# Four-layer graph network on one core: softmax stages written out instead of looped, and two finishing phases split by fifths

## The diff under test

`written_out` takes the same stages and lags as `steps` and emits all 208 steps one after the other, with constants in place of registers in addresses and waits; both softmax stages use it on SyncE, VectorE, TensorE and ScalarE. In `finish_softmax` the last projection, the layer norm and the store of the node table go by fifths of the nodes, each fifth's norm behind its projection. In `finish_mean` the second projection of a fifth is issued behind the first projection of the next, and ScalarE's and VectorE's work is put in the order that goes with it.

```diff
--- before.py
+++ after.py
@@ -517,6 +517,13 @@
             if not (isinstance(c, int) and c < ago):
                 eng.wait_ge(sem, c * each + (1 - ago) * each)
 
+        def written_out(n, *stages):
+
+            for s in range(n + max(lag for lag, _ in stages)):
+                for lag, stage in stages:
+                    if 0 <= s - lag < n:
+                        stage(s - lag, (s - lag) % SLOTS, (s - lag) // SLOTS)
+
         def softmax_edges(layer):
 
 
@@ -605,7 +612,7 @@
                                 sp.dma_start(part_b[h * D:(h + 1) * D, b, :],
                                              row(part, c + h * STEPS).broadcast_to([D, W])).then_inc(got_mask[b], 16)
 
-                        steps(sp, STEPS, (1, load))
+                        written_out(STEPS, (1, load))
                         for b in range(SLOTS):
                             sp.wait_ge(put[b], 32 * (STEPS // SLOTS))
                             sp.wait_ge(put_top[b], 16 * (STEPS // SLOTS))
@@ -704,9 +711,9 @@
                                                  initial=sums[:, 1 - q, 1, W - 1:W], op0=ALU.mult, op1=ALU.add).then_inc(summed, 1)
 
                         if rel:
-                            steps(dve, STEPS, (0, own_values), (3, segment_sums), (2, maxima))
+                            written_out(STEPS, (0, own_values), (3, segment_sums), (2, maxima))
                         else:
-                            steps(dve, STEPS, (0, put_in_bins), (2, segment_sums), (1, maxima))
+                            written_out(STEPS, (0, put_in_bins), (2, segment_sums), (1, maxima))
 
                         step = stepper(dve, m_step)
                         top_a = top[0:D, END, W:W + 1]
@@ -782,9 +789,9 @@
                             mm.then_inc(back, 1)
 
                         if rel:
-                            steps(pe, STEPS, (0, v_columns), (1, score_columns), (3, to_rows))
+                            written_out(STEPS, (0, v_columns), (1, score_columns), (3, to_rows))
                         else:
-                            steps(pe, STEPS, (0, to_columns), (1, count), (2, to_rows))
+                            written_out(STEPS, (0, to_columns), (1, count), (2, to_rows))
 
                     @block.scalar
                     def _(act):
@@ -828,9 +835,9 @@
                                 act.dma_start(edge_rows(scan_out, c + h * STEPS), out_e[:, b, h, :, :]).then_inc(put[b], 16)
 
                         if rel:
-                            steps(act, STEPS, (0, widen), (1, move), (2, exps), (3, copy_out), (4, store))
+                            written_out(STEPS, (0, widen), (1, move), (2, exps), (3, copy_out), (4, store))
                         else:
-                            steps(act, STEPS, (0, move), (1, exps), (2, copy_out), (3, store))
+                            written_out(STEPS, (0, move), (1, exps), (2, copy_out), (3, store))
                         act.wait_ge(parted, 1)
                         a.activation(apart[:, 0:2], apart[:, 0:2], ACT.Exp).then_inc(powered, 1)
 
@@ -1489,7 +1496,8 @@
                 def ring(g):
                     return slice(g % DEEP * COLS, (g % DEEP + 1) * COLS)
                 ZG = 8
-                zgroups = [(z, min(z + ZG, NB)) for z in range(0, NB, ZG)]
+                zgroups = [(z, min(z + ZG, (q + 1) * FIFTH)) for q in range(FIFTHS) for z in range(q * FIFTH, (q + 1) * FIFTH, ZG)]
+                PER_FIFTH = len(zgroups) // FIFTHS
                 with nc.Block() as block:
                     @block.sync
                     def _(sp):
@@ -1505,9 +1513,10 @@
                         sp.dma_start(final_g.rearrange("(b n) -> n b", n=P), final_i[:, :],
                                      allow_slow_non_contiguous=True).then_inc(put_map, 16)
                         sp.wait_ge(put_map, 48)
-                        sp.wait_ge(normed, 1)
-                        sp.dma_start(nodes(table1), Hn[:, :, :]).then_inc(put, 16)
-                        sp.wait_ge(put, 16)
+                        for q in range(FIFTHS):
+                            sp.wait_ge(normed, q + 1)
+                            sp.dma_start(nodes(table1)[:, fifth(q), :], Hn[:, fifth(q), :]).then_inc(put, 16)
+                        sp.wait_ge(put, 16 * FIFTHS)
 
                     @block.gpsimd
                     def _(pool):
@@ -1630,9 +1639,11 @@
                             v.tensor_tensor(X[:, z0:z1, :], X[:, z0:z1, :],
                                             ps_z[:, g % 2, 0:(z1 - z0) * D].rearrange("p (b f) -> p b f", f=D), ALU.add) \
                                 .then_inc(z_taken, 1)
-                        dve.wait_ge(z_taken, len(zgroups))
-                        layernorm_relu(dve, step, small, X, Hn, var_ready, std_ready)
-                        dve.sem_inc(normed, 1)
+                            q, rest = divmod(g + 1, PER_FIFTH)
+                            if rest == 0:
+                                dve.wait_ge(z_taken, g + 1)
+                                layernorm_relu(dve, step, small, X, Hn, var_ready, std_ready, q, fifth(q - 1))
+                                dve.sem_inc(normed, 1)
 
                     @block.tensor
                     def _(pe):
@@ -1692,10 +1703,12 @@
                         act.wait_ge(var_done, 3)
                         a.activation(cols[:, 4:5], cols[:, 4:5], ACT.Sqrt, bias=cols[:, 7:8], scale=1.0 / N).then_inc(std_out, 1)
                         act.wait_ge(scaled, 1)
-                        for z0, z1 in zgroups:
-                            a.activation(Y[:, z0 * NP:z1 * NP], Y[:, z0 * NP:z1 * NP], ACT.Relu, bias=cols[:, 6:7],
-                                         scale=cols[:, 5:6]).then_inc(relued, 1)
-                        layernorm_std(act, small, eps5[:, :], var_ready, std_ready)
+                        for q in range(FIFTHS + 2):
+                            for z0, z1 in zgroups[q * PER_FIFTH:(q + 1) * PER_FIFTH]:
+                                a.activation(Y[:, z0 * NP:z1 * NP], Y[:, z0 * NP:z1 * NP], ACT.Relu, bias=cols[:, 6:7],
+                                             scale=cols[:, 5:6]).then_inc(relued, 1)
+                            if q >= 2:
+                                layernorm_std(act, small, eps5[:, :], var_ready, std_ready, q - 1, fifth(q - 2))
 
         def atanh_over(dve, step, sem_in, sem_out, k, y, norm, s, out_f, at=slice(0, NB)):
 
@@ -1788,11 +1801,13 @@
                         pe.wait_ge(got_w, 64)
                         nc.tensor.transpose(ps_w, w_rows[:, :], ident[0:D, 0:D]).then_inc(w_turned, 1)
                         pe.wait_ge(w_moved, 1)
-                        for q in range(FIFTHS):
-                            pe.wait_ge(agg_ready, q + 1)
-                            lin1.pe(pe, G, w_t[:, :], q * EACH, (q + 1) * EACH, RING)
-                            pe.wait_ge(p_ready, q + 1)
-                            lin2.pe(pe, G[:, :, 0:D], w_p[:, :], q * EACH, (q + 1) * EACH, RING)
+                        for q in range(FIFTHS + 1):
+                            if q < FIFTHS:
+                                pe.wait_ge(agg_ready, q + 1)
+                                lin1.pe(pe, G, w_t[:, :], q * EACH, (q + 1) * EACH, RING)
+                            if q:
+                                pe.wait_ge(p_ready, q)
+                                lin2.pe(pe, G[:, :, 0:D], w_p[:, :], (q - 1) * EACH, q * EACH, RING)
 
                     @block.scalar
                     def _(act):
@@ -1809,16 +1824,25 @@
                         def tanhs(k, to, of):
                             act.wait_ge(ask_tanh, k)
                             a.activation(to, of, ACT.Tanh).then_inc(tanhed, 1)
+                        lin1.act(act, 0, EACH)
                         for q in range(FIFTHS):
-                            at = fifth(q)
-                            lin1.act(act, q * EACH, (q + 1) * EACH)
+                            at, more = fifth(q), q + 1 < FIFTHS
+                            if q:
+                                lin2.act(act, (q - 1) * EACH, q * EACH - 1)
                             layernorm_std(act, s, eps5[:, :], var_ready, std_ready, q + 1, at)
+                            if q:
+                                lin2.act(act, q * EACH - 1, q * EACH)
                             roots(2 * q + 1, nf[:, at])
+                            if more:
+                                lin1.act(act, (q + 1) * EACH, (q + 1) * EACH + 2)
                             tanhs(q + 1, th[:, at], nf[:, at])
+                            if more:
+                                lin1.act(act, (q + 1) * EACH + 2, (q + 1) * EACH + 3)
                             roots(2 * q + 2, np_[:, at])
-                            if q == FIFTHS - 1:
-                                logarithms(act, ask_log, logged, 1, s)
-                            lin2.act(act, q * EACH, (q + 1) * EACH)
+                            if more:
```

(15 more changed lines are left out.)

## The program it belongs to

```python
h = jnp.maximum(_layernorm(x), 0.0)
# layer 0
m = jax.nn.relu(h[src] + edge_attr) + EPS
ex = jnp.exp(m - segment_max(m, dst)[dst])
a = ex / segment_sum(ex, dst)[dst]
agg = segment_sum(m * a, dst)
u = h + agg / norm(agg) * norm(h) * scale
x = x + relu(batchnorm(u @ W1 + b1)) @ W2 + b2
# layer 1
h = jnp.maximum(_layernorm(x), 0.0)
x = x + concat([segment_sum(h[src], dst) / deg, h]) @ W.T + b
# layer 2: hyperbolic attention over the same edges
# layer 3
h = jnp.maximum(_layernorm(x), 0.0)
feat_all = jnp.einsum('ni,rhid->rnhd', h, conv_weights)
s = leaky_relu(el_all[edge_type, src] + er_all[edge_type, dst], 0.2)
e = jnp.exp(s - segment_max(s, dst)[dst])
x = x + segment_sum(feat_all[edge_type, src] * e, dst) / segment_sum(e, dst) + bias
```

## The kernel as it stood

| what | value |
|---|---|
| device time, median of 3 | 12883.76 us (12857.01 to 12890.77) |
| profiled execution, its own time | 12841.23 us |
| profiled execution, span | 12839.5 us |
| mean granted TensorE clock | 0.613 |
| PE busy | 6663.3 us (52%) |
| VectorE (DVE) busy | 6988.1 us (54%) |
| ScalarE (ACT) busy | 4188.1 us (33%) |
| GpSimd (POOL) busy | 7478.3 us (58%) |
| DMA, mean over the span | 82 GB/s |

### Its profile

How to read it: one execution, slowest core, us unless ns; L and a number is a source line. 1 busy time by engine, 2 the same in 40 slices (tenths; PEclk the granted TensorE clock), 3 DMA queues, 4 the chain that set the end, 5 groups by cost and what they waited for, 6 DMA issues and landing times. The chain is left out here.

```text
span 12839.5 us, 129455 instructions
## 1 busy us (share of the span) xinstructions
PE 6663.3 (52%) x28159; PEld 5268.1 (41%) x28159; DVE 6988.1 (54%) x14158; ACT 4188.1 (33%) x8422; POOL 7478.3 (58%) x7574
## 2 busy tenths in 40 slices
PE   0555555533155555541266666666648454555552
PEld 0333333322155555441266666666643333333331
DVE  4555555555355555521555555555542566666665
ACT  0222222211055555540144444444433222222221
POOL 5666666661666666655055555555546665656665
PEclk9666666665577777775555555555555556666655
DMA  4333333340322222220133333333334333333332
GB/s 88 109 107 109 109 108 109 109 86 30 125 55 55 56 56 56 54 49 10 36 78 78 79 78 78 78 78 77 78 60 98 93 103 102 105 101 107 104 103 78
DMA packets 1317881, 1050.64 MB, mean 82 GB/s; under 512 B 817585, under 2 KB 1034504, under 8 KB 1317034
## 3 DMA queue, kind: packets, MB, share of 16 engines
q0 software_dynamic: 243008, 318.86, 13.5%
q1 hardware_dynamic: 677254, 367.08, 11.2%
q10 hardware_dynamic: 397397, 362.35, 8.5%
HBM read 577.78 MB, written 469.43 MB: 82 GB/s over the span
## 5 line engine op out<-in xcount | busy, mean ns | idle before, releaser
L1165 POOL DMA_INDIRECT h_rows_d<-table,h_idx_d x1840 | 1752.4, 952 | 1393.4 <-PE h_ps_sum L1186 809.5
L633 POOL DMA_INDIRECT rows<-table3s,idx_all x1664 | 1612.5, 969 | 1051.4 <-issue 474.7
L633 POOL DMA_INDIRECT rows<-table,idx_all x1664 | 1712.5, 1029 | 817.0 <-issue 475.0
L940 POOL DMA_INDIRECT m_rows<-table,idx_all x1664 | 1574.0, 946 | 909.2 <-issue 452.8
L970 PE MATMUL m_ps_sort<-m_hot_high,m_hot_low 128*128 128x224 f32 x3328 | 1051.4, 495 | 974.1 <-issue 810.1
L970 PEld LDWEIGHTS m_ps_sort<-m_hot_high,m_hot_low 128*128 128x128 f32 x3328 | 916.0, 281 | 1080.7 <-issue 932.0
L1186 PE MATMUL h_ps_sum<-h_rows_d,h_hot 128*128 128x65 f32 x3680 | 829.5, 416 | 644.6 <-DVE h_rows_d L1323 361.3
L1186 PEld LDWEIGHTS h_ps_sum<-h_rows_d,h_hot 128*128 128x128 f32 x3680 | 793.0, 327 | 728.9 <-issue 728.9
L1204 PE MATMUL h_ps_src<-h_near,h_hot_t 128*128 128x65 f32 x3680 | 838.2, 419 | 457.5 <-DMA h_near<-table 245.4
L780 PE MATMUL ps_out<-ident,sums 128*128 128x128 f32 x3328 | 733.0, 387 | 638.6 <-issue 283.4
L1204 PEld LDWEIGHTS h_ps_src<-h_near,h_hot_t 128*128 128x128 f32 x3680 | 803.0, 330 | 490.4 <-issue 489.5
(11 more groups left out here) (424 smaller groups left out, 14325.4 us busy)
## 6 DMA issues: line engine op xcount, KB each, us to landing
scan<-out_e ACTq DMA_DIRECT2D x832, 256.0 KB
h_near<-table SPq DMA_DIRECT2D x1840, 32.5 KB
run_g<-h_run ACTq DMA_DIRECT2D x230, 260.0 KB
part_b<-part SPq DMA_DIRECT2D x832, 64.0 KB
max_b<-top ACTq DMA_DIRECT2D x416, 128.0 KB
scan<-m_out_e SPq DMA_DIRECT2D x416, 128.0 KB
attr<-in_edge_attr SPq DMA_DIRECT2D x415, 128.0 KB
h_rows_d<-table,h_idx_d POOLq DMA_INDIRECT x1840
```

What stands on the lines that cost most here:

```text
L633: pool.indirect_dma_start(out=rows[:, b, k, h * GW:(h + 1) * GW], out_offset=None, in_=table3s.rearrange("n (q f) -> (n q) f", f=HEADS) if ...
L940: pool.indirect_dma_start(out=rows[:, b, k, h * D:(h + 1) * D], out_offset=None, in_=table1, in_offset=bass.IndirectOffsetOnAxis(ap=idx_al ...
L1165: pool.indirect_dma_start(out=rows_d[:, b, k, :], out_offset=None, in_=table2, in_offset=bass.IndirectOffsetOnAxis(ap=idx_d[:, c * BT + k: ...
```

## A guess before measuring

The prediction took GpSimd's gather and the handshake behind it to set the softmax stages' pace. Gains of 20 + 94 + 35 + 50, about 200 us, gave 12884 - 199 = 12685 us, range 12480 to 12850 us.

## Measured

The edit saved 2.3% of the run time.

| | before | changed |
|---|---|---|
| device time, median of 4 | 12880.85 us (12857.01 to 12890.77) | 12583.48 us (12578.51 to 12618.89) |
| ratio | | 0.9774 (95% interval 0.9756 to 0.9792) |
| profiled execution, span | 12839.5 us | 12579.5 us |

What follows compares the result with a forecast made beforehand.

Steps and rivals of the forecast that it cites:

- The loops set little, the gather and the handshake set the pace.: Both softmax stages: GpSimd's gather and the handshake behind it set the pace; first stage gains perhaps 0.1 us per step, 20 us.
- The last stage wins half of its excess over the mean stage, 94 us.: Last softmax stage: written out, it gains about half of its 0.9 us excess per step, 0.45 x 208 = 94 us.
- the other three: Gains forecast outside the last softmax stage: first softmax stage 20 us, first finishing phase 35 us, second finishing phase 50 us.
- Because its longer chain over VectorE carries more waits on registers.: Last softmax stage: reason given for its 94 us gain, more semaphore waits on registers in its longer chain over VectorE.
- The first finishing phase wins 35 us, 25 by overlap of the layer norm and 10 by the store.: First finishing phase: layer norm fits into VectorE's idle time during the projection, the store overlaps too; 25 + 10 = 35 us.
- The second finishing phase wins 50 us, less where GpSimd holds the data back.: Second finishing phase: overlapping projections hides a quarter of 315 us, about 75 us, taken as 50 for GpSimd's gathers.
- Fresh instructions for all steps could cost 0.6 us per step.: Both softmax stages, five engines: instruction fetching costs 250 us over 416 steps, giving about 13050 us; slower by over 0.3%: 0.07.

## Afterwards

### Why the prediction was right in direction and short in size

**The main cause.** The gain of 297 us comes for its greater part from the last softmax stage: 198 us of the 260 us between the two profiled spans. Written out, the stage runs in an even rhythm, 16 gathers and a pause of 3.5 to 4.1 us, two steps in 23.7 us; in loops it fell, for long stretches, into bursts of 16, 8 and 8 gathers with pauses of about 7, 1.7 and 2.3 us, four steps in 50.8 us instead of 47.5 us. In the long pause GpSimd waited for TensorE's transposes, which waited for VectorE, which had itself only just been released (408 us of such waits before, none among the three largest kinds after). With the four loops of this stage alone put back it took 2754 us, beside 2453 to 2473 us with one engine's loop (TensorE's, VectorE's or ScalarE's) on the same chip and 2478 and 2492 us with none on another. Pauses of over 5.5 us counted 77 with all four loops, 2 or 3 with one, and 8 and 12 with none. What exactly a loop delays, so that the step misses the even rhythm, was not measured; the runs show which sets of loops bring it about.

**"The loops set little, the gather and the handshake set the pace."** Right for the first softmax stage: it was forecast to win 20 us and won 5.7 us, within what untouched stages moved. Its 2563 us were already close to the 2530 us of the mean stage, which had no loops but SyncE's, and that comparison was the good step of the forecast. For the last stage the same sentence missed: there the loops, by the handshake that they disturb, were worth 198 us.

**"The last stage wins half of its excess over the mean stage, 94 us."** This was the mis-sized term. It won 198 us: at 2517 us over 208 steps it stands at 12.1 us per step, all of the excess gone. The halving had no row of a trace behind it. This term alone was 104 us short; the other three together were 39 us too high by the two traces.

**"Because its longer chain over VectorE carries more waits on registers."** Wrong as a reason. With VectorE's loop alone put back the stage took 2453 us, with TensorE's 2453 us, with ScalarE's 2473 us, with SyncE's 2541 us, against 2478 and 2492 us in two kernels with none. Those of TensorE, VectorE and ScalarE, which cost nothing singly, cost 187 us together (2679 us). The cost goes with the rhythm that the engines fall into with each other, not with one engine's waits. The page "Runtime: NRT & Kernel Launch" of the Trainium skill says, under "Instruction fetch mechanics", that a taken branch to a target outside the sequencer's window stalls its engine for a fetch. Here a loop of 50 turns on one of those three engines left the stage no longer than without loops, so the runs show no cost of such a stall by itself; whether there are any behind the 187 us, no run here shows.

**"The first finishing phase wins 35 us, 25 by overlap of the layer norm and 10 by the store."** The sum was right, 33 us, by luck: its parts missed in opposite directions, 12.5 us by the norm and 18.6 us by the store. VectorE's idle time between its takes of the projection, twelve times 2.7 us, was in sum enough for four fifths of the norm, but it could not be filled. A fifth of the norm takes VectorE 9.4 us (3142.08 to 3151.45), and meanwhile the two buffers of the projection's result let TensorE get only two groups ahead. VectorE then took two at once and waited 1.5 us for the next. So a fifth of the projection took 12.8 us with the norm in it, where it had taken 8.4 us.

**"The second finishing phase wins 50 us, less where GpSimd holds the data back."** It won 28 us. The caveat named the right engine for another reason: what came late was not the gathered rows, for which VectorE waited once, 19.2 us, but the news of what TensorE had finished. Issuing the second projection behind the first of the next fifth cut its waits from 140 to 27 us, but those of the first projection grew from 175 to 221 us, and a square root of ScalarE's, now behind a copy for the next fifth, kept VectorE for another 27.3 us. As long as GpSimd gathers and scatters, some 280 us of the phase, TensorE did the same 113 matmuls before and after. With the scatters alone held back until the fifths were done, the phase took 542 us beside 607 us: the waits of up to 33 us per group ended 10 us after the last gather and became 1.3 to 3.1 us.

**"Fresh instructions for all steps could cost 0.6 us per step."** Nothing of the kind showed. The first softmax stage took 12.3 us per step before and after, the last one 13.1 and then 12.1, while the two instruction queues carried 161 and 256 packets instead of 64 and 158. Four engines had fresh instructions, not five: GpSimd's were written out already.

### What to carry to other kernels

Where several engines hand a step on to each other under a shared pacemaker, look at the pacemaker's timeline for its bursts and pauses before pricing an overhead: an uneven pattern beside an even one in a sister stage hints at how much is to be had (in the kernel before, 99 bursts of 16 gathers and 5 of 8 in the first softmax stage, 41 of 16 and 114 of 8 in the last). A loop's cost may show only when the engines loop together, so test the set as well as each one. And where results of TensorE are taken in steps of some ten microseconds while GpSimd issues indirect copies, try moving the copies that nobody waits for yet out of that stretch before reordering the engines, and count what the next stage then waits for them.

### What the runs showed of the hardware that was not expected

While GpSimd issues indirect copies back to back (one per 1.25 to 1.3 us), results of TensorE are seen late by the others. In the second finishing phase of the kernel before, two groups of transposes are done by the profile at 5767.2 and 5769.6 us, and ScalarE's copies of them run at 5786.45 and 5820.05. The second copy also needs the matmuls of the group two before it, which are done at 5768.8:

```profile
5766.16 1.04 PE L1391 MATMUL lin_ps_t<-ident,G 125*128 125x125 f32 x4
...
5768.57 1.04 PE L1391 MATMUL lin_ps_t<-ident,G 125*128 125x125 f32 x4
```

```profile
5786.45 0.59 ACT L1415 ACTIVATE lin_rows_t<-lin_ps_t 128x500 f32<-128x500 f32 x1 [21.25 <-DMA m_same_b<-same]
5820.05 0.59 ACT L1415 ACTIVATE lin_rows_t<-lin_ps_t 128x500 f32<-128x500 f32 x1 [33.01 <-DMA m_same_b<-same]
```

TensorE's own waits for ScalarE are short in the same stretch: its matmuls start at 5787.09, 0.05 us after that copy ends. From 5786.45 to 5898.45, ScalarE and VectorE, taken together, are released 22.40, 11.20, 22.40, 11.20, 22.40 and 22.40 us apart, multiples of 11.20 us. The pauses of the last softmax stage look like the same thing, though no run separates it there: in the even rhythm VectorE, ScalarE and GpSimd restart within 0.3 us of each other, 3 to 4 us after GpSimd's last gather. With the scatters held back it was 10.4 us after the last gather. The page "Perfetto Trace Analysis" of the Trainium skill says, under "Tensor Engine Instruction (MATMUL, LD_WEIGHTS)", that TensorE's end in a profile is an estimate and that its semaphore goes out only when PSUM has acknowledged the write; no run here tells how much of the 19 us from 5767.2 to 5786.45 lies between the two. Holding the scatters back shows that the delay goes with GpSimd's copies; whether it is the issuing or the traffic of these copies stays open, and so does where the 11.20 us come from.
